# Graph attention and feed-forward: the linear product three chunks ahead, and the opening in another order

## The chip, the cores and the metric

The kernel runs on one core of a Trainium2 chip. The metric is the device time of one execution in microseconds. Instructions are issued in order on each engine: TensorE (PE, with its weight loads, PEld), VectorE (DVE), ScalarE (ACT), GpSimd (POOL) and SyncE (SP), which only issues transfers. They meet through semaphores, written by hand.

## The reference

`x` is 4096 x 128, `adj` a 4096 x 4096 matrix of zeros and few ones, `in2` 4096 x 128.

```python
def gnn(input1, input2, adj, a1, a2):
    e = input1 @ a1 + (input2 @ a2).T
    e = jnp.where(e > 0, e, 0.2 * e)
    att = jax.nn.softmax(jnp.where(adj > 0, e, NEG), axis=1)
    att = att * jnp.sum(adj, axis=1, keepdims=True)
    att = 0.1 * att + 0.9 * adj
    return att @ input2
x = x + gnn(layernorm(x), input2, adj, a1, a2)
x = x + layernorm(x) @ weight.T + bias
```

## The kernel before

The exponential of a leaky sum splits by the sign of the sum: exp(s1 + s2) where it is positive, exp(0.2 (s1 + s2)) where it is not, and both are products of a row's factor and a column's. So the softmax needs no 4096 x 4096 exponential: it is two products of a 0/1 mask with weights, `plus` with `w_u` and `minus` with `w_v`, and a third one, Y, of `adj` itself with `w_y` for the 0.9 `adj` @ `in2` part and the degree. Each weight is a pair of 16-bit numbers, high and low, side by side, so a product has 257 or 258 columns.

The 4096 rows go in 16 chunks of 256, each of 2 tiles of 128; the contraction over 4096 goes in 4 quarters of 8 blocks of 128. For each chunk:

- POOL loads `adj` in four quarters, turned from 32-bit to bf16 on the way (`load_adj`, L351), into one of four buffers. It also computes the small row terms: `row_sums` (L358 to L370), `factors` (L378 to L387), `post` (L393 to L403).
- ACT makes `steep`, a sign test of s1 + s2 (`sign_tests`, L487), eight instructions a quarter, into one of two halves; also `numerator` (L500), `copy_spread` (L510) and `copy_turned` (L516).
- DVE makes `plus` (L836) and `minus` (L839) of a quarter from `adj` and `steep`; empties the Y accumulators (`linear_part`, L851 to L857: the result is `lin2`, and `y_left` counts it); `epilogue` (L869 to L893) ends the gnn part of a tile, counted by `tile_left`; `post_start` (L900), `post_end` (L908: normalised rows) and `finish` (L921: output) belong to the feed-forward part; `pre_start` (L818 to L826) is the first layernorm of a later chunk.
- PE multiplies (all three products at L649), turns the normalised rows (`turn`, L618) and multiplies them by the weight (`linear`, L643).

Each engine runs `slot(c)` for c = 0 to 15. PE in slot c: the masked products of c, tile 0 and 1 (between the two of tile 1 the turn of chunk c-1), then Y of chunk c+2, tile 0, `linear(c-1)`, Y of c+2, tile 1. DVE in slot c: `linear_part(c+1)`, `finish(c-2)`, `post_end(c-1)`, `pre_start(c+2)`, then the masks of c+1 with the two epilogues of c between them, and `post_start(c)`; in slots 10 to 13 also a quarter of `range_check`. ACT in slot c: the sign tests of c+1, with the numerators of c among them and the copies at the end. From chunk 5 on the row of s1 reaches all partitions through memory (`store_s1` on SP, L283 and L287).

The opening, ahead of slot 0, makes the weights, quarter by quarter, from `in2`: ACT copies it into `w_y` (L524), DVE makes the low parts (`low_y`, L972), the column sums s2 = `in2` @ a2 (L959), their maximum over all partitions by way of two small PE products (L667, L669) and `bd_arg`; then ACT's exponential `bd` (L553), from which come `value_u` (DVE L981) and `value_v` (ACT L544), `high_u`, `high_v` (ACT L529, L535), `low_u`, `low_v` (DVE L991, L999) and the column factors (POOL, `factor_columns`, L409 to L422). `x[0]` and the row of a1 and a2 are loaded by SP ahead of `in2`. In `y_quarter(n, q)`, PE waits at q = 0 for `y_left` to reach 2n, that is for DVE's `linear_part` of both tiles of chunk n-1. PE's order in the opening is Y of chunk 0 (four quarters), Y of 1, the spread of chunk 1's row, then the masked quarters of chunk 0 mixed with the quarters of Y of chunk 2.

Of the kernel before, what the change touches and what calls it, by code (L numbers as in the profile page):

```python
# [39 lines left out]
SPREAD = 5  # L40


def gnn_ffn(nc, x, adj, in2, a_pair, w_t, bias, s1_rows, out):
    with ExitStack() as ctx:
# [36 lines left out]
        a2_bc = steep[:, 1, QJ - 1, :].bitcast(F32)  # L81
# [34 lines left out]
        deg = [[sb(f"deg{b}_{t}", [P, 1], F32) for t in range(TILES)] for b in range(2)]  # L116
# [159 lines left out]
        def _(sp):  # L276
            def store_s1(n, b):
# [11 lines left out]
            sp.dma_start(a_row, a_pair.unsqueeze(0)).then_inc(a_landed, 16)  # L289
            sp.dma_start(x_pre[0][:, :, :], x[0]).then_inc(xpre_landed[0], 16)  # L290
# [7 lines left out]
            store_s1(0, 0)  # L298
            store_s1(1, 1)

            for c in range(CHUNKS):
# [39 lines left out]
        def _(pool):  # L341
# [137 lines left out]
        def _(act):  # L479
# [38 lines left out]

            act.wait_ge(a_spread, 1)
# [31 lines left out]
            sign_tests(0, 0, 0)  # L551
            act.wait_ge(bd_arg_ready, 2)
            nc.scalar.activation(bd[:, :, :], bd_arg[:, :, :], ACT.Exp).then_inc(bd_ready, 1)  # L553
            act.wait_ge(bd_ready, 1)
            for q in range(QUARTERS):
                value_v(q)
                high_u(q)
                high_v(q)
                if q:
                    if q == 1:  # L560
                        act.wait_ge(s2_signs, 2)
                    sign_tests(0, q, 0)
                if q == 2:
                    copy_spread(1, 1)
            exps(0, 0)
# [46 lines left out]
        def _(pe):  # L612
# [48 lines left out]
            pe.wait_ge(consts_ready, 1)  # L661

            pe.wait_ge(a_landed, 16)
# [568 lines left out]
```

## Time and profile before

| | us |
|---|---|
| median of 3 runs (386.89 to 387.84) | 387.1 |
| the profiled execution | 387.39 |
| its span, first to last instruction | 385.5 |
| PE busy | 363.8 (94%) |
| DVE busy | 311.7 (81%) |
| ACT busy | 246.4 (64%) |
| POOL busy | 134.7 (35%) |

All times in the trace count from the span's start. The span is shorter than the execution by what lies around it. A busy PE is one that has work, not one that works at its full rate: the clock has two levels, and the number of products in a stretch shows which one it is.

### The profile page before, as it was taken

The page shows a single profiled execution, that of the slowest core. Times are in us where ns is not written, and L with a number is a line of the kernel's source. Part 1 is how long each engine was busy: PE and PEld are TensorE (multiplying, and loading weights), DVE is VectorE, ACT ScalarE, POOL GpSimd, SP SyncE. Part 2 cuts the span into 40 slices and gives each one's busy share as a digit, 9 for nine tenths or more (in the row PEclk, how much of TensorE's full clock was granted, in tenths as well). Part 3 has the DMA queues.
Part 4 walks back from the last instruction along what each step waited for, and adds up shares of the span by engine and source line. Part 5 has one row for each costly group of instructions (what it writes and reads, how often), then busy time and mean ns, then how long its engine had stood idle before and what let it go on. Part 6 is the DMA issues. An engine that isn't in the chain of part 4 may idle for free.

```text
span 385.5 us, 8770 instructions
## 1 busy us (share of the span) xinstructions
PE 363.8 (94%) x3195; PEld 315.4 (82%) x3195; DVE 311.7 (81%) x791; ACT 246.4 (64%) x630; POOL 134.7 (35%) x257
## 2 busy tenths in 40 slices
PE   1599999999999999999999999999999999999991
PEld 0378888888888888888888888888888888888880
DVE  5999889989996796979687796868899696979732
ACT  4898988787670947658292855819393777767010
POOL 4588041515250606233160605325070523210111
PEclk9999999999999999999999999999999999999996
DMA  7999987566668979799998978997967710010000
GB/s 251 231 215 213 222 169 150 113 137 129 145 15 163 111 120 149 62 207 18 202 68 134 136 71 196 18 204 68 183 88 109 158 24 20 0 16 16 14 15 16
DMA packets 21769, 44.12 MB, mean 114 GB/s; under 512 B 5078, under 2 KB 13020, under 8 KB 21724
## 3 DMA queue, kind: packets, MB, share of 16 engines
q0 software_dynamic: 9216, 33.56, 60.8%
q1 hardware_dynamic: 12508, 9.98, 9.3%
q8 instruction: 26, 0.43, 0.4%
q14 instruction: 19, 0.16, 0.2%
HBM read 74.97 MB, written 2.11 MB: 200 GB/s over the span
## 4 chain that ended last, share of the span: by engine, by line
PE 86%; DVE 6%; ACT 5%; issue 1%; DMA 1%; SPq 0%; POOLq 0%; POOL 0%; DVEq 0%
PE acc_v L649 28%; PE acc_u L649 28%; PE acc_y L649 27%; ACT steep L487 3%; PE small L643 2%; DVE plus L959 2%; DMA plus<-in 1%; PE turned L618 1%; ACT minus L544 1%; ACT weights_v L535 1%; ACT weights_u L529 0%; DVE plus L836 0%; DVE weights_u L991 0%; DVE minus L981 0%; DVE weights_v L999 0%
## 5 line engine op out<-in xcount | busy, mean ns | idle before, releaser
L487 ACT ACTIVATE steep<-s_bc,steep_s 128x256 bf16<-128x256 f32 x512 | 208.0, 496 | 93.0 <-DMA s_bc<-s_rows 83.5
L649 PE MATMUL acc_y<-weights_y,adj_all 128*128 128x257 f16 x1024 | 122.5, 277 | 1.1 <-DVE lin L857 0.8
L649 PE MATMUL acc_u<-weights_u,plus 128*128 128x258 f16 x1024 | 120.5, 273 | 0.6 <-DVE post_st L893 0.6
L649 PE MATMUL acc_v<-weights_v,minus 128*128 128x258 f16 x1024 | 120.4, 273 | 0.0
L649 PEld LDWEIGHTS acc_y<-weights_y,adj_all 128*128 128x128 bf16 x1024 | 101.0, 99 | 17.4 <-DVE lin L857 1.1
L649 PEld LDWEIGHTS acc_u<-weights_u,plus 128*128 128x128 bf16 x1024 | 99.7, 97 | 15.5 <-DVE post_st L893 0.9
L649 PEld LDWEIGHTS acc_v<-weights_v,minus 128*128 128x128 bf16 x1024 | 99.8, 97 | 14.4
L836 DVE TENSOR_TENSOR plus<-adj_all,steep 128x2048 bf16<-128x2048 bf16 x64 | 78.3, 1224 | 10.4 <-ACT steep L487 10.4
L839 DVE TENSOR_TENSOR minus<-adj_all,plus 128x2048 bf16<-128x2048 bf16 x64 | 78.4, 1225 | 2.2
L393 POOL TENSOR_SCALAR post_var<-post_mv 128x2 f32<-128x2 f32 x15 | 3.2, 213 | 157.1 <-DVE post_mv L900 157.1
L351 POOL DMA_DIRECT2D adj_all<-adj x64 | 36.2, 584 | 6.3 <-DMA plus<-in 4.7
L851 DVE SCALAR_TENSOR_TENSOR lin<-acc_y,x_res 128x128 f32<-128x128 f32 x32 | 9.2, 289 | 26.8 <-PE acc_y L649 26.6
L403 POOL TENSOR_TENSOR late<-x,bias_bc 128x128 f32<-128x128 f32 x30 | 13.5, 466 | 32.2 <-DVE late L921 32.2
L500 ACT ACTIVATE num<-acc_u,ac 128x129 f32<-128x129 f32 x32 | 11.3, 356 | 18.7 <-PE acc_u L649 18.7
L874 DVE SCALAR_TENSOR_TENSOR num<-acc_v,ac,num 128x129 f32<-128x129 f32 x32 | 11.3, 353 | 7.3 <-PE acc_v L649 6.3
L382 POOL TENSOR_SCALAR ac_arg<-pre_h 128x2 f32<-128x2 f32 x16 | 12.3, 771 | 3.0 <-POOL pre_h L378 3.0
L378 POOL TENSOR_SCALAR pre_h<-pre_s,g_col 128x2 f32<-128x2 f32 x16 | 12.5, 782 | 0.7 <-POOL pre_s L370 0.6
L878 DVE SCALAR_TENSOR_TENSOR num<-acc_v,ac,num 128x129 f32<-128x129 f32 x32 | 11.3, 353 | 1.1
L889 DVE SCALAR_TENSOR_TENSOR x<-num,zc,lin 128x128 f32<-128x128 f32 x32 | 11.2, 351 | 1.1
L908 DVE TENSOR_SCALAR late<-x,post_mv,post_rstd 128x128 f32<-128x128 f32 x30 | 11.3, 418 | 1.0 <-POOL post_rstd L396 0.9
L361 POOL TENSOR_TENSOR pre_rstd<-pre_var,neg_half 128x2 f32<-128x2 f32 x16 | 11.5, 717 | 1.3
L869 DVE SCALAR_TENSOR_TENSOR num<-acc_u,ac,num 128x129 f32<-128x129 f32 x32 | 11.0, 345 | 0.4 <-ACT num L500 0.4
(93 smaller groups left out, 233.8 us busy)
## 6 DMA issues: line engine op xcount, KB each, us to landing
adj_all<-adj POOLq DMA_DIRECT2D x64, 512.0 KB, 14.1
x_pre<-x SPq DMA_DIRECT2D x16, 128.0 KB, 10.0
plus<-in SPq DMA_DIRECT2D x4, 512.0 KB, 5.8
x_res<-x SPq DMA_DIRECT2D x16, 128.0 KB, 11.5
out<-late SPq DMA_DIRECT2D x15, 128.0 KB, 3.7
s_bc<-s_rows SPq DMA_DIRECT2D x11, 128.0 KB, 8.4
s_rows<-pre_s SPq DMA_DIRECT2D x11, 1.0 KB
out<-late SPq DMA_DIRECT2D x2, 64.0 KB, 2.2
```

The costliest lines, as they stand in the source:

```text
L351: nc.gpsimd.dma_start(adj_b[n % BUFS][:, q * QJ:(q + 1) * QJ, :].rearrange("p a b -> p (a b)"), adj[n, q]).then_inc(adj_landed[n % BUFS][q ...
L361: nc.gpsimd.tensor_tensor(pre_rstd[b][:, :], pre_var[:, :], neg_half[:, :], ALU.pow).then_inc(pre_pool, 1)
L378: nc.gpsimd.tensor_scalar(pre_h[:, :], pre_s1[b][:, :], g_col[:, 0:1], None, ALU.add).then_inc(pre_pool, 1)
L382: nc.gpsimd.tensor_scalar(ac_arg[b][:, 0, :], pre_h[:, :], 1.0 - SLOPE, 0.0, ALU.mult, ALU.min).then_inc(pre_pool, 1)
L403: last_add = nc.gpsimd.tensor_tensor(x1_bias[:, t, :], x1[b][:, t, :], bias_bc[:, :], ALU.add)
L487: ins = nc.scalar.activation(steep[:, h, k, :], s1_bc[b][:, :], ACT.Relu, bias=steep_s2[:, jt:jt + 1], scale=STEEP)
L500: nc.scalar.activation(num[t][:, :], acc_u[t][:, 0:WC], ACT.Copy, scale=ac[b][:, 0, t:t + 1]).then_inc(num_ready, 1)
L649: ins = nc.tensor.matmul(acc[:, 0:width], left[:, jt, cols(t)], right[:, jt, :, :].rearrange("p a b -> p (a b)")[:, 0:width], start=(jt == ...
L836: nc.vector.tensor_tensor(plus[b][:, qs, :], adj_b[f][:, qs, :], steep[:, q % 2, :, :], ALU.is_gt).then_inc(plus_ready, 1)
L839: nc.vector.tensor_tensor(minus[b][:, qs, :], adj_b[f][:, qs, :], plus[b][:, qs, :], ALU.subtract).then_inc(minus_ready, 1)
L874: nc.vector.scalar_tensor_tensor(out=num[t][:, :], in0=acc_v[t][:, 0:WC], scalar=ac[b][:, 2, t:t + 1], in1=num2[t][:, :], op0=ALU.mult, op ...
L878: nc.vector.scalar_tensor_tensor(out=num2[t][:, :], in0=acc_v[t][:, WC:2 * WC], scalar=ac[b][:, 2, t:t + 1], in1=num[t][:, :], op0=ALU.mul ...
```

## The change

Y of chunk c+3 is made in slot c, where it was Y of c+2 (`AHEAD = 3`); `lin2` and `deg` get three buffers, and `lin` goes: the first of `linear_part`'s sums is written over `x_res`. DVE's slot c begins with `linear_part(c+2)`, and the loads of `x_res` move on SP. In the opening ACT issues the loads of x and of the row; POOL starts the adjacency when x has landed (before: the first quarter of `in2`), with one quarter ahead of `row_sums`, and issues chunk 2 ahead of the column factors; ACT makes two quarters of sign tests ahead of `bd`; DVE makes `low_y(0)` behind the first quarter of column sums; PE makes Y of chunk 0, quarter 0, ahead of the maximum's products, 18 products of constants while it waits (`warm`), and the masked quarters and Y quarters in another order, with Y of chunk 3 at the end.

```diff
+AHEAD = 3
-        a2_bc = steep[:, 1, QJ - 1, :].bitcast(F32)
+        a2_bc = minus[0][:, 0, :].bitcast(F32)
-        lin = [sb(f"lin{t}", [P, D], F32) for t in range(TILES)]
-        lin2 = [[sb(f"lin2_{b}_{t}", [P, D], F32) for t in range(TILES)] for b in range(2)]
+        lin2 = [[sb(f"lin2_{b}_{t}", [P, D], F32) for t in range(TILES)] for b in range(AHEAD)]
...
@@ SP
+            def load_res(n, b):
+                sp.wait_ge(y_left, 2 * n - 2)
+                sp.dma_start(x_res[b][:, :, :], x[n]).then_inc(xres_landed[b], 16)
-            sp.dma_start(a_row, a_pair.unsqueeze(0)).then_inc(a_landed, 16)
-            sp.dma_start(x_pre[0][:, :, :], x[0]).then_inc(xpre_landed[0], 16)
...
             store_s1(0, 0)
+            load_res(2, 0)
+            load_res(3, 1)
             store_s1(1, 1)
...
-                if c + 2 < CHUNKS:
-                    sp.wait_ge(y_left, 2 * c + 2)
-                    sp.dma_start(x_res[b][:, :, :], x[c + 2]).then_inc(xres_landed[b], 16)
...
+                if c + 4 < CHUNKS:
+                    load_res(c + 4, b)
@@ POOL
-            pool.wait_ge(in2_landed[0], 16)
-            load_adj(0, (0, 1))
+            pool.wait_ge(xpre_landed[0], 16)
+            load_adj(0, (0,))
             row_sums(0, 0)
-            load_adj(0, (2, 3))
+            load_adj(0, (1, 2, 3))
             load_adj(1)
+            load_adj(2)
             factor_columns()
             factors(0, 0, True)
-            load_adj(2)
+            load_adj(3)
             row_sums(1, 1)
             factors(1, 1, False)
-            load_adj(3)
@@ ACT
+            act.dma_start(x_pre[0][:, :, :], x[0]).then_inc(xpre_landed[0], 16)
+            act.dma_start(a_row, a_pair.unsqueeze(0)).then_inc(a_landed, 16)
...
             sign_tests(0, 0, 0)
+            act.wait_ge(s2_signs, 2)
+            sign_tests(0, 1, 0)
             act.wait_ge(bd_arg_ready, 2)
             nc.scalar.activation(bd[:, :, :], bd_arg[:, :, :], ACT.Exp).then_inc(bd_ready, 1)
             act.wait_ge(bd_ready, 1)
             for q in range(QUARTERS):
                 value_v(q)
+                if q == 2:
+                    sign_tests(0, 2, 0)
                 high_u(q)
                 high_v(q)
-                if q:
-                    if q == 1:
-                        act.wait_ge(s2_signs, 2)
-                    sign_tests(0, q, 0)
                 if q == 2:
                     copy_spread(1, 1)
+            sign_tests(0, 3, 0)
             exps(0, 0)
@@ PE
+            def warm(count):
+                for _ in range(count):
+                    nc.tensor.matmul(acc_v[0][:, 0:P], ident[:, :], ones[:, :], start=True, stop=True)
             pe.wait_ge(consts_ready, 1)
             pe.wait_ge(a_landed, 16)
             nc.tensor.matmul(a_ps, ones[0:1, :], a_row, start=True, stop=True).then_inc(a_spread, 1)
+            warm(6)
             spread(0, 0)
+            warm(12)
+            pe.wait_ge(wy_ready, 1)
+            y_quarter(0, 0)
             pe.wait_ge(smax_ready, 1)
...
+            for q in range(1, QUARTERS):
                 pe.wait_ge(wy_ready, q + 1)
                 y_quarter(0, q)
-            for q in range(QUARTERS):
-                y_quarter(1, q)
-            spread(1, 1)
+            y_quarter(1, 0)
+            y_quarter(1, 1)
             pe.wait_ge(g_ready, 1)
             pe.wait_ge(factor_cols, 2)
             masked_quarter(0, 0)
+            y_quarter(1, 2)
+            y_quarter(1, 3)
+            spread(1, 1)
             masked_quarter(0, 1)
             y_quarter(2, 0)
+            y_quarter(2, 1)
             masked_quarter(0, 2)
-            y_quarter(2, 1)
-            masked_quarter(0, 3)
             y_quarter(2, 2)
             y_quarter(2, 3)
+            masked_quarter(0, 3)
+            for q in range(QUARTERS):
+                y_quarter(3, q)
             spread(2, 0)
...
-                if ahead(c, 2):
-                    y_product(c + 2, 0, (f + 2) % BUFS)
+                if ahead(c, AHEAD):
+                    y_product(c + AHEAD, 0, (f + AHEAD) % BUFS)
                 linear(c - 1)
...
@@ DVE
-                if n >= 2:
-                    dve.wait_ge(tile_left, g - 3)
-                nc.vector.scalar_tensor_tensor(out=lin[t][:, :], in0=acc_y[t][:, 0:D], scalar=y_scale,
+                if n >= AHEAD:
+                    dve.wait_ge(tile_left, g + 1 - 2 * AHEAD)
+                nc.vector.scalar_tensor_tensor(out=x_res[b][:, t, :], in0=acc_y[t][:, 0:D], scalar=y_scale,
...
                     dve.wait_ge(s2_ready, 1)
                     nc.vector.tensor_scalar(steep_s2[:, 0:QJ], s2[:, 0:QJ], STEEP, None,
                                             ALU.mult).then_inc(s2_signs, 1)
+                    low_y(0)
...
-            low_y(0)
+            low_y(1)
             dve.wait_ge(smax_turned, 1)
...
-            low_y(1)
             low_y(2)
+            low_y(3)
             dve.wait_ge(bd_ready, 1)
             value_u(0)
-            low_y(3)
+            value_u(1)
             for q in range(QUARTERS):
                 low_u(q)
                 low_v(q)
-                if q < QUARTERS - 1:
-                    value_u(q + 1)
+                if q < QUARTERS - 2:
+                    value_u(q + 2)
...
             def slot(c, f):
                 b = f % 2
+                if ahead(c, 2):
+                    for t in range(TILES):
+                        linear_part(c + 2, t, b)
                 if inner(c):
-                    if ahead(c, 1):
-                        for t in range(TILES):
-                            linear_part(c + 1, t, 1 - b)
```

## Rows read from the trace of the kernel before

**Rows 1.** The page, part 4: shares of the chain that ended last, by engine.

```profile
PE 86%; DVE 6%; ACT 5%; issue 1%; DMA 1%; SPq 0%; POOLq 0%; POOL 0%; DVEq 0%
```

**Rows 2.** Timeline of PE: start us, us, engine, line, operation, tiles, count [idle before <-releaser].

```profile
15.34 10.13 PE L649 MATMUL acc_y<-weights_y,adj_all 128*128 128x257 f16 x64
26.24 5.54 PE L649 MATMUL acc_y<-weights_y,adj_all 128*128 128x257 f16 x48 [0.78 <-DVE lin L857]
32.05 1.96 PE L649 MATMUL acc_y<-weights_y,adj_all 128*128 128x257 f16 x16 [0.28 <-DMA adj_all<-adj]
...
57.90 1.07 PE L649 MATMUL acc_u<-weights_u,plus 128*128 128x258 f16 x8 [0.64 <-DVE post_st L893]
```

**Rows 3.** Windows, PE alone: stretch, us, PE busy (count), granted clock, DMA share, GB/s.

```profile
15.40:18.40 3.00, 3.00 (x16) 1.00 1.05 210
...
21.20:24.20 3.00, 3.00 (x29) 1.00 1.05 212
...
379.60:385.50 5.90, 1.27 (x3) 0.50 0.09 26
```

**Rows 4.** Timeline of ACT in the opening.

```profile
10.27 1.06 ACT L524 ACTIVATE weights_y<-plus 128x1024 f16<-128x1024 f32 x1 [0.19 <-DMA plus<-in]
...
11.70 3.30 ACT L487 ACTIVATE steep<-s_bc,steep_s 128x256 bf16<-128x256 f32 x8
...
16.34 2.45 ACT L544 ACTIVATE minus<-plus,bd 128x128 f32<-128x128 f32 x8
...
20.44 1.04 ACT L535 ACTIVATE weights_v<-minus 128x1024 f16<-128x1024 f32 x1
```

**Rows 5.** Timeline of POOL: the first of `factor_columns`.

```profile
16.41 0.83 POOL L409 TENSOR_SCALAR d_lifted<-bd 128x32 f32<-128x32 f32 x1 [4.03 <-ACT bd L553]
```

**Rows 6.** Timeline of DVE: linear parts of chunk 1 from 35.71, then two products.

```profile
35.71 0.28 DVE L851 SCALAR_TENSOR_TENSOR lin<-acc_y,x_res 128x128 f32<-128x128 f32 x1
...
36.88 1.22 DVE L991 SCALAR_TENSOR_TENSOR weights_u<-weights_u,minus 128x1024 f16<-128x1024 f16 x1
38.02 1.22 DVE L999 SCALAR_TENSOR_TENSOR weights_v<-minus,weights_v 128x1024 f16<-128x1024 f32 x1
```

**Rows 7.** Issues of `in2` (SP), of `adj` (POOL), and the first `adj` quarter's landing.

```profile
1.57 1.84 SPq L292 DMA_DIRECT2D plus<-in  x4
...
6.22 1.35 POOL L351 DMA_DIRECT2D adj_all<-adj  x2 [4.75 <-DMA plus<-in]
...
DMA to landing us min/median/max: 7.9/7.9/7.9
```

**Rows 8.** DMA queues, 6.0 to 9.9, then 42.8 to 50: packets, MB, share of 16 engines.

```profile
q1 hardware_dynamic: 629, 1.43, 100.4%
...
q0 software_dynamic: 358, 1.31, 89.9%
q1 hardware_dynamic: 357, 0.30, 15.8%
```

**Rows 9.** Windows of slots 13, 14: PE, PEld, DVE, ACT, POOL busy (count); PE's turn.

```profile
323.42:345.55 22.13, 22.13 (x200) 19.37 (x198) 19.42 (x53) 13.97 (x37) 4.95 (x11) 1.00 0.08 14
345.55:360.52 14.97, 14.97 (x136) 13.14 (x134) 13.87 (x24) 8.94 (x24) 0.90 (x2) 1.00 0.03 10
...
367.68 0.38 PE L618 MATMUL turned<-ident,late 128*128 128x128 f32 x2
```

**Rows 10.** Timeline of DVE in slots 13, 14 and the start of 15.

```profile
323.62 0.29 DVE L851 SCALAR_TENSOR_TENSOR lin<-acc_y,x_res 128x128 f32<-128x128 f32 x1 [2.62 <-PE acc_y L649]
...
343.31 0.25 DVE L900 BATCH_NORM_AGGREGATE post_mv<-post_st 128x2 f32<-128x6 f32 x2
...
347.33 1.49 DVE L836 TENSOR_TENSOR plus<-adj_all,steep 128x2048 bf16<-128x2048 bf16 x1
...
362.53 0.25 DVE L900 BATCH_NORM_AGGREGATE post_mv<-post_st 128x2 f32<-128x6 f32 x2
...
364.01 0.88 DVE L908 TENSOR_SCALAR late<-x,post_mv,post_rstd 128x128 f32<-128x128 f32 x2 [0.90 <-POOL post_rstd L396]
```

**Rows 11.** Timeline of ACT: the tests for chunk 15.

```profile
340.51 6.49 ACT L487 ACTIVATE steep<-s_bc,steep_s 128x256 bf16<-128x256 f32 x16 [3.30 <-DMA s_bc<-s_rows]
```

More of the change, by code:

```diff
@@ L112, in gnn_ffn @@
         num2 = [sb(f"num2_{t}", [P, WC], F32) for t in range(TILES)]
-        lin = [sb(f"lin{t}", [P, D], F32) for t in range(TILES)]
-        lin2 = [[sb(f"lin2_{b}_{t}", [P, D], F32) for t in range(TILES)] for b in range(2)]
+        lin2 = [[sb(f"lin2_{b}_{t}", [P, D], F32) for t in range(TILES)] for b in range(AHEAD)]
         zc = [sb(f"zc{t}", [P, 3], F32) for t in range(TILES)]
-        deg = [[sb(f"deg{b}_{t}", [P, 1], F32) for t in range(TILES)] for b in range(2)]
+        deg = [[sb(f"deg{b}_{t}", [P, 1], F32) for t in range(TILES)] for b in range(AHEAD)]
         x1 = [sb(f"x1_{b}", [P, TILES, D], F32) for b in range(2)]
@@ L659, in product @@
                 return ins
-            pe.wait_ge(consts_ready, 1)
-            pe.wait_ge(a_landed, 16)
-            nc.tensor.matmul(a_ps, ones[0:1, :], a_row, start=True, stop=True).then_inc(a_spread, 1)
-            spread(0, 0)
-            pe.wait_ge(smax_ready, 1)
-            nc.tensor.transpose(g_ps[0:1, :], s2_max[:, :], ident[:, :]).then_inc(smax_turned, 1)
-            pe.wait_ge(top_ready, 1)
-            nc.tensor.matmul(g_bc_ps, ones[0:1, :], top[0:1, :], start=True, stop=True).then_inc(top_spread, 1)
             def y_product(n, t, f):
@@ L706, in masked_quarter @@
                         ins.then_inc(tile_done, 1)
-            for q in range(QUARTERS):
+            def warm(count):
+                for _ in range(count):
+                    nc.tensor.matmul(acc_v[0][:, 0:P], ident[:, :], ones[:, :], start=True, stop=True)
+            pe.wait_ge(consts_ready, 1)
+            pe.wait_ge(a_landed, 16)
+            nc.tensor.matmul(a_ps, ones[0:1, :], a_row, start=True, stop=True).then_inc(a_spread, 1)
+            warm(6)
+            spread(0, 0)
+            warm(12)
+            pe.wait_ge(wy_ready, 1)
+            y_quarter(0, 0)
+            pe.wait_ge(smax_ready, 1)
+            nc.tensor.transpose(g_ps[0:1, :], s2_max[:, :], ident[:, :]).then_inc(smax_turned, 1)
+            pe.wait_ge(top_ready, 1)
+            nc.tensor.matmul(g_bc_ps, ones[0:1, :], top[0:1, :], start=True, stop=True).then_inc(top_spread, 1)
+            for q in range(1, QUARTERS):
                 pe.wait_ge(wy_ready, q + 1)
                 y_quarter(0, q)
-            for q in range(QUARTERS):
-                y_quarter(1, q)
-            spread(1, 1)
+            y_quarter(1, 0)
+            y_quarter(1, 1)
             pe.wait_ge(g_ready, 1)
@@ L951, in _, with low_y @@
             nc.vector.memset(w_y[:, :, 0, D:WC], 1.0)
+            def low_y(q):
+                qs = slice(q * QJ, (q + 1) * QJ)
+                dve.wait_ge(wy_high, q + 1)
+                nc.vector.scalar_tensor_tensor(out=w_y[:, qs, 1, 0:D], in0=in2_f[:, qs, :], scalar=WSCALE,
+                                               in1=w_y[:, qs, 0, 0:D], op0=ALU.mult,
+                                               op1=ALU.subtract).then_inc(wy_ready, 1)
             pre_start(0, 0)
@@ L966, in _ @@
                                             ALU.mult).then_inc(s2_signs, 1)
-            def low_y(q):
-                qs = slice(q * QJ, (q + 1) * QJ)
-                dve.wait_ge(wy_high, q + 1)
-                nc.vector.scalar_tensor_tensor(out=w_y[:, qs, 1, 0:D], in0=in2_f[:, qs, :], scalar=WSCALE,
-                                               in1=w_y[:, qs, 0, 0:D], op0=ALU.mult,
-                                               op1=ALU.subtract).then_inc(wy_ready, 1)
+                    low_y(0)
             def value_u(q):
@@ L1172, in _ @@
                     for t in range(TILES):
-                        ins = nc.vector.scalar_tensor_tensor(out=lin[t][:, :], in0=acc_y[t][:, 0:D],
+                        ins = nc.vector.scalar_tensor_tensor(out=lin2[0][t][:, :], in0=acc_y[t][:, 0:D],
                                                              scalar=1.0 - GAMMA, in1=x_res[0][:, t, :],
```

16 lines of the change are left out of this document (8 added, 8 removed).

## The prediction

> **What bounds the kernel now.** I read the page first, for the shares: PE has work for 363.8 of 385.5 us and the chain that ended last is 86% PE [rows 1]. So a change helps only where PE waits or runs slowly. The timeline of PE shows where that is: the first large product starts at 15.34, there are gaps of 0.78, 0.28 and 0.64 us before 26.24, 32.05 and 57.90, and then none that is listed until the last tile's tail [rows 2]. The products from 15.34 are also slow: 16 in 3.0 us, against 29 in 3.0 us from 21.2 on, which is the lower of the clock's two levels (1.2 GHz) against the upper (2.4 GHz); before 15.34 PE had been idle most of the time [rows 3]. 64 products took 10.13 us, where at the later rate (32 in 3.58 us, from 360.52 to 364.10, which is two of them in 7.16 up to the turn at 367.68 [rows 9]) they take 7.16: 3.0 us lost. So in the opening some 4.7 us lie after 15.34 (3.0 + 0.78 + 0.28 + 0.64), and the idle start itself. The view by windows then gives the end: a slot with a Y product takes PE 22.13 us, the one without takes 14.97 [rows 9].
>
> All sums are made against the profiled execution, 387.39 us (span 385.5 and 1.9 around it); the median of the runs is 387.1, 0.3 less, and I subtract that at the end.
>
> **What the new opening waits for.** Of 4.7 us not all can be had. In the new order PE does Y of chunk 0 earlier and warm, but the first Y quarter of chunk 1 still waits until DVE has emptied both accumulators (the two `linear_part(0, t, 0)`, `y_left` at 2). Before, that came at 26.24, right behind DVE L857 [rows 2], because Y of chunk 0 ended late. After, it comes from ACT. ACT now makes a second quarter of sign tests before the exponential `bd`, on which everything of the u and v weights hangs. From the landing L of the last quarter of `in2`:
> - ACT: one copy of 1.06, the copy of the spread row 0.4 (between the end at 11.33 and 11.70), two quarters of sign tests at 3.2 each (8 in 3.30, of which the pipeline's 0.1 overlaps), the exponential 0.3 [rows 4]: `bd` is ready at L + 8.15. That beats the DVE side: with `low_y(0)` (1.14 more) ahead of three quarters of row products and `low_y(1)` before the maximum comes back, `bd_arg` is there by about L + 7, so these moves cost nothing while ACT's 6.4 us of tests cover them; without that cover 1.1 us each.
> - then, on DVE, where such products stand 1.14 apart in a run (L991 to L999) [rows 6], two `value_u`, `low_u`, `low_v`, one more `value_u`, with `high_u` 3.3 us and `high_v` 4.3 us after `bd` on ACT (2.35 for eight values, 0.95 for each copy [rows 4]): 3.3 + 1.14 + 1.14 + 1.14 = 6.7; and 1.2 for the two linear parts (35.71 to 36.88 [rows 6]), with semaphores 8.0.
> So Y of chunk 1 starts at L + 16.15. With the old L (10.25, ACT L524 at 10.27 right behind it [rows 4]) that is 26.4, the old time. PE then has no gap: `factor_cols` (POOL, seven small instructions from 16.41 on) is wanted 11.6 us after `bd`, and POOL had time for it and for more; the issue of chunk 2's loads falls into its 4.03 us wait [rows 5]; each quarter of masks is done at least 1 us before PE comes, because PE has eight Y quarters more or less between the masked ones. The three gaps are then 0.92 us gained after the start at 26.24 (0.28 + 0.64; the 0.78 ends at 26.24 itself). The warm products gain nothing of their own: they end Y of chunk 0 at about 23 instead of 25.5, and PE waits for `y_left` all the same. The constant matmuls (18 of 128 columns, in four-byte numbers; bounds from 0.11 us each, a 16-bit product of 257 columns, to 0.6) lie in PE's idle time before the first adjacency quarter is there, 7.9 us after its issue [rows 7]; uncovered they would cost 2 to 11 us, of which at most those behind 12 us would show.
>
> **L itself.** The SyncE queue issued `in2` from 1.57 on [rows 7]; two issues of 0.4 us in front of it move to ACT, so it comes 0.8 us earlier; the 128 KB of x now share that time, 0.35 us at 368 GB/s (1.43 MB in 3.9 us [rows 8]). Lower bound of L: 9.8. But POOL now waits for x instead of the first `in2` quarter, and so starts the adjacency at about 3.1 instead of 6.22. Before, from 6.0 to 9.9 all packets are of q1 (629, 100% of the engines' time), none of POOL's q0, though the first was issued at 6.22 [rows 7, 8]: its first packets come only when the `in2` ones end. In the other place where both queues had work (42.8 to 50), q0 and q1 have 358 and 357 packets: one to one [rows 8]. If the adjacency gets in at 3.1 + 3.7 (the old delay, until 9.9), the last quarter of `in2` and a third of the one before are left, and beside each goes as much of the adjacency, at 2.5 us a quarter (1.31 MB in 90% of 7.2 us [rows 8]): 1.33 x 2.5 = 3.3, L = 13.1 at most (upper bound). The first row is the nearer in time and load, the second in order of arrival; I take the middle, L = 11.3 (Y of chunk 1 at 27.45): against the old 26.24 a loss of 1.2, with the 0.92 of gaps gained a net loss of 0.3. Bounds: a gain of 1.2 (L = 9.8: 25.95, 0.3 + 0.92) and a loss of 2.1 (L = 13.1: 29.25).
>
> The Trainium skill, in DMA: Bandwidth & Descriptors, Queues, rings and completion order, says that each DMA engine goes round its queues packet by packet. By that rule alone an early adjacency always delays `in2`, and the opening would lose 2.1 us; the rows from 42.8 agree, those from 6.0 don't. It is rival A below.
>
> **What the new end costs.** With Y three ahead, the last Y product is in slot 12, so slots 13 and 14 have none: PE asks for 14.97 us in each, and in slot 15 for 7.16 us more (360.52 to 367.68) until it turns chunk 14's normalised rows: 37.1 us after the start of slot 13 [rows 9]. DVE can't shorten its side. From the start of slot 13 (323.42) to its L900 it took 19.89 us without a listed gap; from there to the next masks, by the same sequence at 362.53 to 364.81 (L900, L921, POOL's two, L908), 2.28 us; the masks and two epilogues of slot 14, 347.33 to 362.53, 15.2 us, of which 0.5 I take off for two short waits on PE's products [rows 10]; then 2.28 again for chunk 14. Sum 19.89 + 2.28 + 14.7 + 2.28 = 39.1 us. So PE, never idle there before (it turned at 367.68 where L908 had ended at 364.89), now waits 39.1 - 37.1 = 2.0 us. What is late before that is inside it: ACT's tests for chunk 15 start at 340.51, 17.1 us after slot 13's start, behind the landing of `s_bc` [rows 11]; with the other two quarters and two copies the turned rows of chunk 13 are ready at 30.9, wanted at 29.5. After the turn the tail (17.8 us) is the old one. Bounds: 0 (if DVE enters slot 13 earlier; its idle of 2.62 there is a wait for PE [rows 10]) and 2.5 (its waits stay).
>
> **The rest at nothing.** Writing in place of `lin` is the same instruction. The x_res loads now stand on SyncE behind `y_left`, ahead of chunk 3's x and of the output stores; their consumer is two slots (44 us) away, and of the loads there only those of chunks 2 and 3 are nearer, in the opening, 10 us and more ahead. Y of chunk c+3 is wanted a slot and more (over 22 us) after its adjacency is issued, which landed in 7.9 in the opening's crowd [rows 7]. No new work on any engine but the 18 matmuls.
>
> **Sum.** 387.39 + 0.3 (opening) + 2.0 (end) = 389.7; as a median 389.4 us.
>
> **The rivals.**
> - A, full sharing of the DMA engines: L = 13.1, opening loses 2.1: 391.2. PE then sits from about 23 to 29.3. In the old tail, between the last products (about 376.2) and 379.6, PE had next to nothing to do, and the granted clock is 0.50 from then on [rows 3]; a fall like that costs up to 3.0 us more (the old start at the lower level): 394.1. Such a fall can also come on top of my own case (idle 23 to 27.4): up to 392.4. For it: one packet to one. Against: the rows at 6.0. Chance 0.30 for 390.7 and above, by either way.
> - B, `in2` not disturbed: L = 9.8, opening gains 1.2, end loses 2.0: 387.9, no change that can be told. For it: 629 packets of q1 alone. Chance 0.19.
> - C, faster: the end's stall doesn't come. Mechanism: DVE's slot 13 is as long as it is because it begins with the linear part that waits for PE; if DVE's work of slots 13 and 14 (19.42 and 13.87 us busy [rows 9], 33.3 in all) were packed without any wait, it would fit into PE's 37.1, and with B's opening the time is 387.1 - 1.2 = 385.9 or, with a little of the clock's 3.0, down to 384.5. It decides from the point where DVE needs less than 37.1 us from slot 13's start to chunk 14's rows. Against it: the two 2.28 us of POOL's round trip and the epilogue of slot 14 stand in that order. Chance 0.13.
> - D, the change doesn't do what it says: the constant matmuls end too early, PE is at the lower level again for Y of chunk 0. Then Y of chunk 0 ends near 26, as before, still ahead of the 27.4 that I expect: nothing in the time; it stays in my case.
>
> **Numbers.** The forecast, 389.4, own range 388.3 to 390.7, has 0.38; A 0.30; B 0.19; C 0.13. 0.3% of 387.1, about what can be told from no change, is 1.2 us: faster is below 385.9, slower above 388.3. C gives faster 0.12, B and a rest of C same 0.21, the forecast and A slower 0.67. Range for 8 in 10: from 386.6 (all of B, a part of C) to 392.9 (A without its full clock loss).
>
> **What would show it.** The first Y quarter of chunk 1 begins right behind DVE L857 (moved lines), 8 us after ACT's exponential, at 27.4 (26 for B, 29 for A), with PE idle in front of it for 3 us or more. ACT's last copy of `in2` starts at 11.3. q0 has packets before 9 us. No gap of PE from there to slot 14. In slot 15, or at the end of 14, PE waits some 2 us for ACT's copy or for DVE's L908, and DVE has no idle from slot 13 to there. It is wrong if Y of chunk 1 waits for something else (an adjacency quarter, `wy_ready`), or if PE shows no gap at 355 to 370.

## The result, and the profile after

The changed kernel took 391.1 us (median of 4 runs, 390.88 to 392.3), the one before, in the same comparison, 387.1 us (386.89 to 387.84): a ratio of 1.011, interval 1.010 to 1.012. It is slower by 4.0 us. The forecast was 389.4 us, range 386.6 to 392.9, with 0.67 for slower. The profiled execution took 391.12 us with a span of 389.3, 3.8 more than before.

PE's timeline, which answers to [rows 2] and to the turn in [rows 9] (columns as there):

```profile
13.02 1.95 PE L655 MATMUL acc_y<-weights_y,adj_all 128*128 128x257 f16 x16 [0.45 <-DMA adj_all<-adj]
...
17.40 5.62 PE L655 MATMUL acc_y<-weights_y,adj_all 128*128 128x257 f16 x48
27.48 5.00 PE L655 MATMUL acc_y<-weights_y,adj_all 128*128 128x257 f16 x32 [4.45 <-DVE lin L875]
...
331.80 3.74 PE L655 MATMUL acc_u<-weights_u,plus 128*128 128x258 f16 x32
...
362.38 0.71 PE L649 MATMUL small<-wt_sb,late 128*128 128x128 f32 x4 [0.92 <-ACT late L519]
...
370.84 0.44 PE L624 MATMUL turned<-ident,late 128*128 128x128 f32 x2 [0.59 <-DVE late L926]
```

Y of chunk 0 starts 2.3 us earlier and runs at the upper level, so it ends at 23.0. Then PE stands still for 4.45 us, and the first Y quarter of chunk 1, called Y(1,0) from here on, starts at 27.48, where it had started at 26.24. From there to slot 14 no gap is listed, and at the end there are two, of 0.92 us (end of slot 14) and 0.59 us (slot 15).

Windows of the changed kernel (stretch, us; PE, PEld, DVE, ACT, POOL busy with counts; granted clock, DMA share, GB/s), which answer to [rows 3]:

```profile
20.00:23.00 3.00, 3.00 (x28) 2.40 (x25) 2.99 (x4) 3.00 (x8) 2.85 (x4) 1.00 1.06 213
23.10:26.60 3.50, 0.00 (x0) 0.00 (x0) 3.47 (x6) 3.50 (x10) 3.33 (x4) 1.00 1.07 218
26.80:30.00 3.20, 2.52 (x12) 1.79 (x13) 2.95 (x6) 3.20 (x10) 2.81 (x4) 0.50 1.04 207
30.20:36.00 5.80, 5.80 (x54) 5.05 (x52) 5.45 (x12) 5.03 (x10) 5.13 (x9) 1.00 1.06 220
```

At the end of the stretch in which PE did nothing, from 26.7 on, the granted clock is 0.50, the lower level (1.2 GHz), and it still is when PE takes up its work. The 32 products from 27.48 to 32.31 take 4.83 us; at the upper level, as between 331.80 and 335.38, 32 take 3.58. So the fall costs 1.25 us.

DVE's timeline shows what ended the idle stretch. It stands against [rows 6], where the same products are 1.14 apart:

```profile
18.00 2.36 DVE L976 SCALAR_TENSOR_TENSOR weights_y<-plus,weights_y 128x1024 f16<-128x1024 f32 x2
20.27 2.38 DVE L1000 SCALAR_TENSOR_TENSOR minus<-plus,bd 128x1024 f32<-128x1024 f32 x2
22.66 1.23 DVE L1010 SCALAR_TENSOR_TENSOR weights_u<-weights_u,minus 128x1024 f16<-128x1024 f16 x1
23.80 1.23 DVE L1018 SCALAR_TENSOR_TENSOR weights_v<-minus,weights_v 128x1024 f16<-128x1024 f32 x1
24.96 1.28 DVE L1000 SCALAR_TENSOR_TENSOR minus<-plus,bd 128x1024 f32<-128x1024 f32 x1
26.17 0.28 DVE L869 SCALAR_TENSOR_TENSOR x_res<-acc_y,x_res 128x128 f32<-128x128 f32 x1
...
27.13 0.29 DVE L875 SCALAR_TENSOR_TENSOR lin<-acc_y,x_res 128x128 f32<-128x128 f32 x1
```

No row has an idle time: DVE goes from one product to the next, and the linear parts of chunk 0, which had all they needed when Y ended at 23.0, come in their turn at 26.17.

The ledger of the 3.8 us by which the span grew:

- 1.24 for the later start (27.48 against 26.24);
- 1.25 for the clock;
- 1.27 gained from there to slot 13. That stretch took 297.18 us before and 304.32 after, of which 7.16 are the one more Y and 1.25 the clock's. The gaps of 0.28 and 0.64 and some unlisted ones are gone;
- 1.94 lost at the end: from the start of slot 13 to the turn PE took 39.04 us (331.80 to 370.84) for 37.1 of work;
- 0.6 in the last store, which landed 3.4 us after its issue instead of 2.8. No cause for it was found in the kernel: in the eleven experiments it lies between 2.8 and 3.5 us.

Sum: 1.24 + 1.25 - 1.27 + 1.94 + 0.6 = 3.76.

### The profile page after: what moved, and what is told of

It reads as the page before. It is cut to its first block, busy times and chain, and to the rows that moved or that the text cites. A ratio compares the mean times of both kernels' runs of the same rounds, so it can differ in the third digit from the quotient of the medians.

```text
span 389.3 us, 8841 instructions
## 1 busy us (share of the span) xinstructions
PE 367.4 (94%) x3231; PEld 319.6 (82%) x3231; DVE 311.4 (80%) x791; ACT 246.1 (63%) x630; POOL 131.7 (34%) x257
## 4 chain that ended last, share of the span: by engine, by line
PE 81%; DVE 12%; issue 4%; DMA 1%; POOL 1%; ACT 0%; POOLq 0%; ACTq 0%; DVEq 0%
PE acc_y L655 28%; PE acc_u L655 25%; PE acc_v L655 25%; DVE plus L854 2%; DVE plus L985 2%; PE small L649 2%; DVE weights_y L976 1%; DMA late<-a_pair 1%; DVE minus L1000 1%; PE turned L624 1%; DVE late L926 1%; DVE num L896 0%; DVE num L892 0%; DVE x L907 0%; PE small L635 0%
## 5 line engine op out<-in xcount | busy, mean ns | idle before, releaser
L655 PE MATMUL acc_y<-weights_y,adj_all 128*128 128x257 f16 x1024 | 120.8, 275 | 4.9 <-DVE lin L875 4.5
L869 DVE SCALAR_TENSOR_TENSOR x_res<-acc_y,x_res 128x128 f32<-128x128 f32 x32 | 9.2, 289 | 30.3 <-PE acc_y L655 29.1
L892 DVE SCALAR_TENSOR_TENSOR num<-acc_v,ac,num 128x129 f32<-128x129 f32 x32 | 11.3, 353 | 4.1 <-PE acc_v L655 3.0
L926 DVE TENSOR_SCALAR late<-x,post_mv,post_rstd 128x128 f32<-128x128 f32 x30 | 11.5, 423 | 1.9 <-POOL post_rstd L399 1.8
L361 POOL TENSOR_SCALAR pre_var<-pre_mv 128x2 f32<-128x2 f32 x16 | 3.7, 230 | 26.7 <-DVE pre_mv L839 26.6
L896 DVE SCALAR_TENSOR_TENSOR num<-acc_v,ac,num 128x129 f32<-128x129 f32 x32 | 11.3, 353 | 1.1
L836 DVE BATCH_NORM_STATS2 pre_st<-x_pre 128x6 f32<-128x128 f32 x32 | 7.6, 276 | 5.2 <-DMA x_pre<-x 4.6
```

What stands on the lines that cost most here:

```text
L655: ins = nc.tensor.matmul(acc[:, 0:width], left[:, jt, cols(t)], right[:, jt, :, :].rearrange("p a b -> p (a b)")[:, 0:width], start=(jt == ...
L892: nc.vector.scalar_tensor_tensor(out=num[t][:, :], in0=acc_v[t][:, 0:WC], scalar=ac[b][:, 2, t:t + 1], in1=num2[t][:, :], op0=ALU.mult, op ...
L896: nc.vector.scalar_tensor_tensor(out=num2[t][:, :], in0=acc_v[t][:, WC:2 * WC], scalar=ac[b][:, 2, t:t + 1], in1=num[t][:, :], op0=ALU.mul ...
L926: ins = nc.vector.tensor_scalar(xn[:, t, :], x1[b][:, t, :], post_mv[:, t, 0:1], post_rstd[:, t:t + 1], ALU.subtract, ALU.mult)
```

## The experiments

My theory after the result had three parts: the start of Y(1,0) hangs on DVE's queue; the clock falls behind PE's idle stretch and costs 1.2 us and more; the end costs 1.9 us because two slots in a row have no Y product. The rivals: the start hangs on ACT's exponential or on a landing; the clock falls whatever PE does; the end is hidden by something else. The kernel before took 387.1 to 387.5 us in these comparisons; ratios are to it. Edits are against the changed kernel where nothing else is said. What is compared between comparisons is the time above the kernel before, by medians: 4.0 us for the changed kernel.

**The end alone.** Y of chunk 15 again in slot 13, its linear part in slot 14.

```
+ n = c + AHEAD if c + AHEAD < CHUNKS - 1 else c + 2 if c == CHUNKS - 3 else None
+ if n is not None: y_product(n, t, n % BUFS)
- if ahead(c, AHEAD): y_product(c + AHEAD, t, (f + AHEAD) % BUFS)
```

> The changed kernel with Y of chunk 15 moved back from slot 12 to slot 13 (and its linear part to slot 14), so that only slot 14 is without a Y product, as before the change. My theory of the end: in the changed kernel the turn in slot 15 comes 39.0 us after slot 13's start, PE's work up to there is 37.1, so 1.9 us are lost. Here PE should have no gap at 355 to 372 and the time falls by 1.9 us (1.5 to 2.3), to about 389.2. Rival (the 3.7 us all come from the opening and the last store): no change, and the gaps move to another place.

Measured: 390.8 us, ratio 1.009 (1.007 to 1.010). The waits at the end are gone (no listed gap before 383), but in this profile the clock was at the lower level for 6.8 us of the opening instead of 3.4, and the 32 products behind the gap took 6.4 us:

```profile
27.65 6.53 PE L655 MATMUL acc_y<-weights_y,adj_all 128*128 128x257 f16 x32 [4.58 <-DVE lin L876]
...
370.96 0.38 PE L624 MATMUL turned<-ident,late 128*128 128x128 f32 x2
```

From the end of those 32 products to the turn this kernel took 336.94 us (34.02 to 370.96), the changed one 338.53 (32.31 to 370.84): 1.6 gained, where the theory had 1.9. But the turn comes as late as before the edit, since the opening lost 1.7. By the medians it is 3.3 us above the kernel before, 0.7 better than the changed one. So the waits at the end do come from the two slots without a Y product, and in this profile the clock took the gain back. Whether it did so in the other three executions is not shown: their mean clocks (0.984 to 0.987) are those of the changed kernel, and they took 390.4 to 391.0 us.

**The idle stretch alone.** 18 constant matmuls in front of Y(1,0).

```
+ warm(18)
  y_quarter(1, 0)
```

> The changed kernel with 18 more constant matmuls on PE ahead of the first Y quarter of chunk 1, where PE waits 4.45 us. Theory of the clock: the 32 Y products behind that wait took 5.00 us instead of 3.74 because the granted clock was 0.50 from 26.70 to 30.12; kept busy, PE runs them at the upper level, and the time falls by 1.2 us (1.0 to 1.4). Rival: the slow products come from the adjacency's landing or from the weights; then they stay slow and the time stays. The matmuls take about 4 us of the 4.45, so they should not delay anything.

Measured: 390.4 us, ratio 1.008 (1.006 to 1.010), 2.9 above the kernel before, 1.1 better than the changed one. The clock stayed at the upper level up to the tail, and the same products took 3.6 us:

```profile
22.94 4.18 PE L706 MATMUL acc_v<-ones,ident 128*128 128x128 f32 x36
27.55 3.75 PE L655 MATMUL acc_y<-weights_y,adj_all 128*128 128x257 f16 x32 [0.43 <-DVE lin L876]
...
362.30 0.71 PE L649 MATMUL small<-wt_sb,late 128*128 128x128 f32 x4 [2.01 <-ACT late L519]
```

The clock's 1.2 us came in the opening, and PE was ahead by that until the end of slot 14, where its wait for ACT grew from 0.92 to 2.01 us. The mean clock was 0.989 to 0.992 in all four executions, where the changed kernel's was 0.984 to 0.987. So this fall goes with PE's idleness; and a gain before slot 13 is partly given back at the end.

**ACT's order alone.** The second quarter of sign tests again behind the first high copies.

```
- act.wait_ge(s2_signs, 2)
- sign_tests(0, 1, 0)          # ahead of bd
+ if q == 1: act.wait_ge(s2_signs, 2); sign_tests(0, 1, 0)   # behind high_v(1)
```

> The changed kernel with ACT's second quarter of sign tests back behind the first high copies (as before the change), so that the exponential comes as soon as its argument is there. In the changed kernel the argument was there at 18.1 and the exponential at 18.96 to 19.2. If the start of Y of chunk 1 hangs on the exponential by a fixed 8.3 us, it moves from 27.5 to 26.6 and the time falls by 0.9 us; if PE's wait (then 3.6 us) is short enough for the clock to stay up, by 2.1. Rival (it hangs on DVE's own queue or on Y of chunk 0): no change. ACT's later tests come 3.2 us later, against its idle 4.9 us ahead of the spread row's copy.

Measured: 391.9 us, ratio 1.0125 (1.0105 to 1.0146). The exponential ran at 18.15 instead of 18.96, and Y(1,0) started at 27.54 instead of 27.48 (ACT's timeline, then PE's):

```profile
18.15 0.26 ACT L558 ACTIVATE bd<-bd_arg 128x64 f32<-128x64 f32 x1 [3.88 <-DVE bd_arg L1034]
...
27.54 5.10 PE L656 MATMUL acc_y<-weights_y,adj_all 128*128 128x257 f16 x32 [4.49 <-DVE lin L876]
```

So in this kernel the chain "`bd` plus 8.0" does not set the start: what stands in front of the linear parts is DVE's queue.

**x and the row issued by SyncE.** This alone brings about the case that the prediction feared.

```
+ sp.dma_start(a_row, ...); sp.dma_start(x_pre[0], x[0])   # ahead of in2
- act.dma_start(x_pre[0], x[0]); act.dma_start(a_row, ...)
```

> The changed kernel with the loads of x and of the row of a1 and a2 issued by SyncE ahead of in2 again. In the changed kernel x landed at 5.6 (3.25 before), though issued earlier, and that moved DVE's column sums to 7.2 and their end to 15.4. If ACT's queue is the cause, x lands at about 3.3 here, the sums end near 14.1, the second quarter of tests needn't wait (1.5 us in the changed kernel), Y of chunk 1 starts at about 26.5 and the time falls by 1.0 us, by up to 2.2 with the clock. Rival A of the prediction is tested too: the adjacency is then issued at about 3.4; if it shares the engines one to one with in2, the last in2 quarter lands at 12 to 13 instead of 9.2 and the time rises by 1 to 2 us.

Measured: 394.2 us, ratio 1.019 (1.015 to 1.024). x landed at 3.3 us, GpSimd issued the adjacency at 3.6, and the last quarter of `in2` landed 10.6 us after its issue (7.1 in the changed kernel). Y(1,0) started at 29.91, 16.3 us after that landing, and here DVE did wait for ACT:

```profile
21.73 2.37 DVE L1000 SCALAR_TENSOR_TENSOR minus<-plus,bd 128x1024 f32<-128x1024 f32 x2 [1.37 <-ACT bd L560]
...
28.59 0.28 DVE L869 SCALAR_TENSOR_TENSOR x_res<-acc_y,x_res 128x128 f32<-128x128 f32 x1
```

The exponential ended at L + 8.1 and Y(1,0) followed at L + 16.3, the prediction's chain to 0.2 us, with L = 13.6. In the changed kernel, with L = 9.22, that chain would have been through at 25.4, and DVE's queue was later. The DMA queues of this kernel from 9 to 14 us (packets, MB, share of 16 engines):

```profile
q0 software_dynamic: 211, 0.80, 78.8%
q1 hardware_dynamic: 206, 0.46, 26.5%
```

As many packets of the one queue as of the other, as in [rows 8] from 42.8. By the Trainium skill, DMA: Bandwidth & Descriptors, Queues, rings and completion order, each engine goes round its queues packet by packet; with these counts the trace agrees. The first packets of q0 came between 7.6 and 7.8, 4.0 us and more after GpSimd's issue at 3.57.

**The adjacency's early issue, in the kernel before.** There GpSimd's first wait was changed, and nothing else.

```
- pool.wait_ge(in2_landed[0], 16)
+ pool.wait_ge(xpre_landed[0], 16)
```

> The kernel before with one word changed: GpSimd waits for x instead of the first quarter of in2 before it issues the adjacency. Theory (one packet to one: an adjacency issued early takes half of the engines from what is left of in2): the first adjacency issue at 3.6 instead of 6.22, the last quarter of in2 lands at 13.6 instead of 10.25, and the opening ends some 3 us later: 390.5 us (389.5 to 391.5). Rival (SyncE's packets go first, as from 6.0 to 9.9 in the kernel before): in2 stays at 10.3 and the time at 387.1 us or a little under.

Measured: 388.7 us, ratio 1.0035 (1.002 to 1.005). The detail of the `in2` issues, whose last started at 3.0, and PE's timeline:

```profile
DMA to landing us min/median/max: 4.2/5.9/10.1
```

```profile
17.07 9.38 PE L649 MATMUL acc_y<-weights_y,adj_all 128*128 128x257 f16 x64
27.23 7.33 PE L649 MATMUL acc_y<-weights_y,adj_all 128*128 128x257 f16 x64 [0.77 <-DVE lin L857]
```

The landing is as the theory had it (13.07, expected 13.6, before 10.25), but the time rose by 1.4 us only, to less than the 389.5 to 391.5 expected. Of the 2.8 us by which `in2` came later, the first product of Y was 1.7 late (17.07 against 15.34) and Y(1,0) 1.0 (27.23 against 26.24), as Y of chunk 0 took 9.38 us instead of 10.13. The same 1.0 is left at the start of slot 13 (324.40 against 323.42).

**SyncE's issue of x with GpSimd's old wait.** The changed kernel with x and the row on SyncE, as above, and GpSimd's first wait as in the kernel before (for `in2`).

> x and the row issued by SyncE again, and GpSimd waits for the first quarter of in2 before it issues the adjacency, as in the kernel before; all else is the changed kernel. Theory (x took 4.8 us instead of some 2 because it shared the engines with in2, and that put off DVE's column sums by some 1.8 us; the adjacency does harm only if it is issued before in2 is through): x lands at 3.3, in2 at 10.3, the sums end at 13.5, Y(1,0) starts at 25.6, 389.2 us, or 388 where the clock stays up. Rival (in2's landing at 9.2 was the gain, and it is given up here): Y(1,0) at 28.5, 392 us.

Measured: 393.1 us (390.4 to 394.2), ratio 1.014. Both theories missed. x landed at 3.2, `in2` at 9.86 and the column sums were through at 14.2; Y(1,0) still started at 27.76. The trace shows an order that neither had in it:

```profile
14.91 1.95 PE L655 MATMUL acc_y<-weights_y,adj_all 128*128 128x257 f16 x16 [0.90 <-DMA adj_all<-adj]
16.70 0.27 PE L718 MATMUL acc_v<-ident,s_max 128*1 128x128 f32 x1
```

PE has the first Y quarter in front of the transpose of the column maximum, so the maximum waited for the first adjacency quarter, 8.7 us behind its issue here, and DVE waited for PE (1.36 us in front of L1027). From there its queue ran as in the changed kernel. No run took this order alone back. The clock fell here too, from 25.9 to 32.7, and the 32 products of Y(1,0) and its next quarter took 5.9 us (27.76 to 33.69).

**Both cures together**: the end alone and the 18 constant matmuls.

> Both changes of the first two runs at once: the Y product of chunk 15 back in slot 13, and 18 constant matmuls in front of Y(1,0). Theory (the two terms are separate: some 1.9 us of PE's wait in slots 13 to 15, and 1.2 us of lower clock behind the idle stretch of the opening): 391.1 - 1.9 - 1.2 = 388.0 us, Y(1,0) at the upper level in under 3.8 us and no wait of PE for ACT or DVE in slots 14 and 15. Rival (the time of each goes into the wait of the other, as with the constant matmuls alone, where the wait at the end grew by 1.1 us): no better than the better of the two alone, 390.3 us or more.

Measured: 389.8 us (389.3 to 390.6), ratio 1.006 (1.004 to 1.008), 2.4 above the kernel before. The theory's 388.0 is missed: the 3.1 us that I had read from the profiles as gaps and clock are not reached. By medians the two would nearly add up (0.7 and 1.1 better alone, 1.6 together), but the rival stays open, as the interval overlaps that of the constant matmuls alone (1.006 to 1.010). In its profile the clock fell earlier, from 17.7 to 21.1 us, behind PE's two short waits for the maximum; Y of chunk 0 ended at 24.5, and the 4.0 us of constant matmuls then stood in the way: Y(1,0) started at 28.49.

**DVE's order alone.** The linear parts of chunk 0 earlier, and the first masks ahead of the third value product.

```
  value_u(1)
+ linear_part(0, t, 0)   # both tiles
  low_u(0); low_v(0)
+ masks(0, 0, 0, 0)
  value_u(2)
- linear_part(0, t, 0); masks(0, 0, 0, 0)
```

> On DVE's queue alone: the two linear parts of chunk 0 stand behind the second value product instead of behind the first low parts, and the masks of chunk 0's first quarter ahead of the third value product. Theory (the start of Y(1,0) hangs on DVE's own order and on nothing that lands or that ACT makes): the linear parts run at 23.1 to 24.4, Y(1,0) starts at 24.4 instead of 27.48, PE's idle stretch falls from 4.45 to 1.4 us and the clock doesn't fall; 1 to 1.5 us of it come back as a wait for the second quarter of masks, so 391.1 - 3.1 - 1.25 + 1.3 = 388.1 us (387.6 to 389.5). Rival (the exponential plus 8.0 us, or the landing of in2 plus 16.15, is what sets it): Y(1,0) stays at 27.4 and the time at 391.1.

Measured: 389.0 us (387.2 to 389.7), ratio 1.004 (1.002 to 1.006), 1.7 above the kernel before, 2.3 better than the changed one.

```profile
23.93 3.96 PE L655 MATMUL acc_y<-weights_y,adj_all 128*128 128x257 f16 x32 [0.86 <-DVE lin L875]
...
359.92 1.03 PE L649 MATMUL small<-wt_sb,late 128*128 128x128 f32 x4 [2.37 <-ACT late L519]
360.74 5.11 PE L655 MATMUL acc_u<-weights_u,plus 128*128 128x258 f16 x32
365.68 3.74 PE L655 MATMUL acc_v<-weights_v,minus 128*128 128x258 f16 x32
```

Y(1,0) starts 3.55 us earlier, and the clock doesn't fall behind a wait of 0.86. This settles what set the start: DVE's order. The edit moves the first masks too, so the 2.3 us are the worth of both moves. The profile also shows where more than half of the gain went. PE is 3.9 us ahead at the start of slot 13 (327.88 against 331.80) and 1.6 at the turn (369.26 against 370.84): the wait at the end of slot 14 grew to 2.37 us and the clock fell behind it, so that 32 products took 4.94 us.

**DVE's order and the end together.**

> The order of DVE's opening of the run before (linear parts of chunk 0 earlier) and the Y product of chunk 15 back in slot 13. In the profile of the run with the DVE order alone PE waited 2.37 us in slot 15 for ACT's copy, and the clock fell right behind, where 32 products took 5.0 us instead of 3.6. Theory (both belong to the two slots without a Y product): both go, 389.0 - 2.4 - 1.4 = 385.2 us, and with what the opening's clock may do 385 to 387: at or under the kernel before. Rival (a fall of the clock comes somewhere in every run, whether PE waited there or not, and the gain in waiting is spent there, as with the first pair of changes together): 387.5 us or more.

Measured: 387.3 us (385.2 to 388.5), ratio 0.9995 (0.9975 to 1.0015): no difference from the kernel before, and the best that was found. The theory's 385.2 is missed, and 387.3 lies between its band (up to 387) and the rival's 387.5.

```profile
17.18 0.56 PE L720 MATMUL acc_v<-top,ones 1*128 1x1 f32 x2 [1.13 <-DVE top L1028]
17.68 6.95 PE L655 MATMUL acc_y<-weights_y,adj_all 128*128 128x257 f16 x48
...
322.71 0.71 PE L649 MATMUL small<-wt_sb,late 128*128 128x128 f32 x4 [1.10 <-ACT late L519]
```

The wait of 2.37 us and the fall behind it are gone. What remains is a new wait of 1.10 us in slot 12, which now has no Y product either, one of 0.40 in slot 13, and, in this profile, a fall of the clock at 17.2, right behind PE's waits of 0.70 and 1.13 for the maximum. Executions with a mean clock of 0.995 took 386.3 and 386.6, those at 0.986 and 0.988 took 387.5 to 388.5. But the fastest, 385.2, had 0.993, so the clock isn't all that differs between them.

**The short waits filled.** Nine more constant matmuls in the last kernel: two and four around the maximum's transpose, three in front of Y(1,0).

> The run before last (linear parts of chunk 0 earlier, Y of chunk 15 in slot 13) with nine more constant matmuls in PE's three short waits of the opening: two ahead of the maximum's transpose, four ahead of its spreading, three ahead of Y(1,0). In that run's profile the clock fell at 17.2, between two such waits, and 48 products took 6.95 us instead of 5.6; the runs with a mean clock of 0.995 took 386.3 to 386.6 us, those at 0.986 to 0.988 took 387.5 to 388.5. Theory (the fall follows PE's short idle stretches, and what is left between this kernel and the one before is mainly the clock): no fall in the opening, mean clock 0.993 or more, 385.9 us, and the runs lie closer together. Rival (the falls come without regard to what PE does in these 2 us, or the matmuls put off the maximum's round trip by as much): 387.3 us, as without them.

Measured: 387.2 us (385.6 to 388.9), ratio 1.000 (0.9986 to 1.0015). In the profile the clock never falls before the tail, PE's only waits behind 17.5 are 0.29, 0.34, and 1.43 and 0.40 in slots 12 and 13, and the span is 385.3, 0.2 less than before. The mean clocks are higher than without (0.991 to 0.994 but for one) and the median is the same, so the 385.9 of the theory is missed. So the clock doesn't explain why this kernel is no faster than the one before; what does stays open.

**The constant matmuls of the change taken out.**

```
- warm(6)
- warm(12)
```

> The changed kernel without the 18 constant matmuls in front of Y of chunk 0. Theory (they gain nothing of their own: Y(1,0) hangs on DVE, whose queue gets to the linear parts at 26.2): Y of chunk 0 runs at the lower level and ends at about 26 instead of 23.0, PE's idle stretch in front of Y(1,0) shrinks to 1.5 us or so, and the clock, which rose late, doesn't fall again: 391.1 us, or up to 1.2 less. Rival (they are worth what the prediction gave them up to, the 3.0 us of the lower level): 394 us.

Measured: 393.8 us (392.2 to 394.7), ratio 1.015 (1.011 to 1.020), 6.7 above the kernel before: 2.7 us slower than with them.

```profile
13.77 3.49 PE L655 MATMUL acc_y<-weights_y,adj_all 128*128 128x257 f16 x16 [4.18 <-DMA adj_all<-adj]
...
18.05 5.62 PE L655 MATMUL acc_y<-weights_y,adj_all 128*128 128x257 f16 x48
28.15 6.57 PE L655 MATMUL acc_y<-weights_y,adj_all 128*128 128x257 f16 x32 [4.49 <-DVE lin L873]
...
366.09 0.71 PE L649 MATMUL small<-wt_sb,late 128*128 128x128 f32 x4 [2.38 <-ACT late L519]
```

My theory was wrong here in each step but the first. The first quarter did run slowly, 16 products in 3.49 us instead of 1.95 (the granted clock reads 1.00 from 13.8 to 17.0, so the lower level is told by the count alone). But the rate rose right behind it, and Y of chunk 0 ended at 23.7 all the same. PE again stood idle for 4.5 us, and this time the clock stayed down for 6.8 us. Against the changed kernel: 0.7 later at Y(1,0), since the first quarter, begun 0.75 later on its landing and slow, holds up the maximum's transpose (17.09); 1.6 in the products behind the gap; 0.9 more waiting in slots 14 and 15. How long the clock stays down varied between the runs, so the 1.6 is not to be put down to the matmuls alone. The executions of the two kernels just touch (392.2 to 394.7 here, 390.9 to 392.3 with them).

## Why the prediction was right, and where it was not

The verdict holds: slower, 391.1 measured, inside the range around 389.4. But it lies outside the forecast's own range (388.3 to 390.7), in the part that the prediction gave 0.30 together with rival A: its own case with a fall of the clock on top. Going by its steps:

- **The end, 2.0 us: right.** 39.1 us from slot 13 to the turn were forecast, 39.04 measured, against 37.1 of work. Both named late comers show: ACT's copy (0.92 us, behind tests that began at 348.29, when `s_bc` had landed, and at 355.21, when DVE was done with the masks before) and DVE's L926 (0.59). Rival C, that the stall doesn't come, is out. What I didn't see is that the size is not fixed: a PE that arrives earlier waits longer (2.01 and 2.37 us).
- **L, the landing of `in2`: wrong.** Forecast 11.3, measured 9.22. The mechanism exists: an adjacency issued at 3.6 did put off `in2` to 13.1 and 13.6 in two experiments, which is rival A's 13.1. The rows of before that seemed to speak against it (q1 alone from 6.0 to 9.9) don't: q0's first packets come 3.1 to 4.2 us after the first issue in five profiles (issues at 3.57, 3.58, 5.88, 6.14, 6.22; first packets at 7.6, 7.6, 9.0, 9.8, 10.0), and in the first two `in2` still had packets to send. But in the changed kernel the adjacency wasn't issued at 3.1. I had x land at 3 as if it still had the engines to itself; from ACT's queue, beside `in2`, it took 4.8 us instead of 2.1, so GpSimd issued at 5.88, and from 6 to 9 all 486 packets are q1's. The sign "q0 has packets before 9 us" failed with it. For L it was rival B, `in2` not disturbed, that came true, but not B's gain, since L did not set the start.
- **L + 16.15 as the only chain: wrong.** The chain itself is sound (L + 16.3 in the run with a late `in2`), but it wasn't the longer one. From L = 9.22 it gives 25.4; measured was 27.48, L + 18.3. The late x (and the row of a, for which PE waited 5.1 us instead of 2.1) put off DVE's column sums to 7.2 us (6.1 before). From there DVE's queue has no idle time up to the linear parts but 0.47 us, and `low_y(0)`, 1.1 us, now stands among the sums. I had put DVE's side at "about L + 7" for the exponential's argument, and it was L + 8.9 (18.08). That an earlier x alone would move the start is not shown: with x at 3.2 and the column sums through 1.2 us earlier it stayed at 27.76, behind the wait for the maximum. The start at 27.48, forecast 27.45, is thus a term 2.1 too high and one 2.1 too low: the agreement is luck.
- **The gaps regained, 0.92: held**, 1.27 with the unlisted ones.
- **The clock's fall: missing from the sum.** It stood in rival A as something that could come "on top of my own case", at up to 3.0 us. It came, at 1.25 us in this profile and 2.8 in that of the first experiment. With 4.4 us of idle PE forecast in the prediction itself (23 to 27.4), and a row of before with the clock at 0.50 behind a PE with little to do [rows 3], it belonged in the sum. This and the last store's 0.6, less 0.35 of gaps regained beyond the forecast, are the distance between forecast and result.
- **"The warm products gain nothing of their own": wrong**, 2.7 us by the medians of the run without them, of which the clock's part is uncertain as said. Rival D, which gave nothing for the case that Y of chunk 0 runs slowly, had the same step wrong.
- **The lower level at 15.34: told by the count only.** [rows 3] give the granted clock as 1.00 both where 16 products and where 29 took 3.0 us. So the rows show the half rate, and that it is the clock's lower level is inferred: the slow stretch is gone where constant matmuls stood in front of it.
- **The rest at nothing**: held. No wait in the steady slots, x_res and the adjacency were never late there.

## What to carry to other kernels

When the work in front of a wait becomes faster, ask what ends the wait: here it was DVE's queue, in which the two linear parts, 1.2 us in all and ready at 23, stood behind three products that could wait. Moving them up, with the first masks, was worth 2.3 us. An idle stretch on PE can be paid twice, once as time and once as the slower products behind it (4.45 and 1.25 us here). Looking ahead one chunk further moves the shortage to the last slots, where the other engines set the pace. Moving a load to a free queue is not free either: beside `in2`, x took 4.8 us instead of 2.1, and what waited for x moved with it.

## What was not expected of the hardware

- In six profiles PE stood idle for 4.1 to 5.3 us in front of Y(1,0). The granted clock was at the lower level for 3.4 us in two of them and for 6.8 in four, and the changed kernel (3.4) and the one with the end alone edited (6.8) are the same up to there. It also fell in three of the profiles, not in others, behind two waits of 0.6 to 0.9 and 1.1 us. In the two profiles in which constant matmuls filled the stretch in front of Y(1,0) and no fall had come by then, none came there. Executions of the kernel with DVE's order and the end together lie 3.3 us apart (385.2 to 388.5), those of the kernel before in the same comparison, all but one (390.6), 1.4 (386.4 to 387.8); the falls are a likely part of it.
- A 128 KB load issued by ACT at 0.73, beside 512 KB quarters from SyncE, landed after 4.8 us; issued by SyncE ahead of them it took 2.1. With both queues busy, from 9 to 14 us, q1 and q0 sent as many packets (206 and 211), though q0's held more (0.80 MB against 0.46).
- `in2` was delayed whenever the adjacency was issued by 3.6 us (landings at 13.1 and 13.6), and not when it was issued at 5.9, 6.1 or 6.2 (9.2, 9.9 and 10.3).
